# Decoder layer on 8 cores: the far part of the scan by per-head stationary operands in PSUM, score products on GpSimd

**Profile.** The page is one execution under the profiler, slowest core; times in us unless marked ns, Lnnn a source line. Parts: engine busy times, 40 slices in busy tenths (PEclk is TensorE's granted clock), DMA queues, the critical chain, the costliest instruction groups (busy, mean ns, idle before and its releaser), DMA issues.

```text
span 394.1 us, 8333 instructions; the slowest of 8 cores (386.8 to 394.1 us)
## 1 busy us (share of the span) xinstructions
PE 349.7 (89%) x2814; PEld 272.0 (69%) x2814; DVE 327.9 (83%) x790; ACT 213.9 (54%) x586; POOL 118.4 (30%) x97
## 2 busy tenths in 40 slices
PE   1998898889989989999999999989878898999993
PEld 1898566688877777787878777777635366857750
DVE  3669999899999999999999999999977883654453
ACT  4655545787776667667657767666510551221110
POOL 0744225344334344334334434343101001000000
PEclk9999899999999999999999999999999997559997
DMA  7998451299888799999987986999960000000000
GB/s 197 330 331 169 167 209 59 27 344 273 234 285 242 237 257 288 236 246 309 269 242 244 292 283 220 244 262 218 252 259 2 1 2 0 2 0 1 2 0 13
DMA packets 27221, 71.42 MB, mean 181 GB/s; under 512 B 3910, under 2 KB 4042, under 8 KB 26664
## 3 DMA queue, kind: packets, MB, share of 16 engines
q1 hardware_dynamic: 27180, 70.90, 62.8%
HBM read 70.72 MB, written 0.16 MB: 180 GB/s over the span
## 4 chain that ended last, share of the span: by engine, by line
DVE 43%; issue 27%; PE 9%; ACT 1%; DVEq 1%; POOL 0%; POOLq 0%
DVE v L111 19%; DVE m_xs L1154 8%; DVE m_x_dt L1161 3%; PE bank L930 3%; DVE m_yg L1197 2%; DVE m_y L1190 2%; DVE m_yw L1209 1%; DVE acc L1218 1%; DVE m_y_off L1183 1%; PE bank L891 1%; DVE m_gate L1177 1%; DVE m_nib_dn L1225 1%; PE bank L941 1%; PE bank L968 1%; PE bank L951 1%
## 5 line engine op out<-in xcount | busy, mean ns | idle before, releaser
L1406 POOL TENSOR_TENSOR w_lo<-raw_w,w_hi 128x512 fp32r<-128x512 f32 x61 | 80.3, 1317 | 123.0 <-ACT w_hi L1021 123.0
L111 DVE SCALAR_TENSOR_TENSOR v<-bank,first,v 128x256 f32<-128x256 f32 x192 | 91.5, 476 | 5.1 <-PEq L173 0.7
L104 PE MATMUL bank<-x_hi,w_hi 128*128 128x260 f32 x256 | 78.2, 305 | 14.0 <-issue 12.6
L104 PEld LDWEIGHTS bank<-x_hi,w_hi 128*128 128x128 f32 x256 | 48.2, 188 | 40.1 <-issue 38.9
L106 PE MATMUL bank<-x_hi,w_lo 128*128 128x260 f32 x256 | 72.4, 283 | 0.0
L105 PE MATMUL bank<-x_lo,w_hi 128*128 128x260 f32 x256 | 72.4, 283 | 0.0
L1041 ACT ACTIVATE m_xs<-v 128x256 f32<-128x256 f32 x64 | 26.7, 418 | 59.9 <-DVE v L111 59.7
L106 PEld LDWEIGHTS bank<-x_hi,w_lo 128*128 128x128 f32 x256 | 48.3, 189 | 0.0
L105 PEld LDWEIGHTS bank<-x_lo,w_hi 128*128 128x128 f32 x256 | 48.2, 188 | 0.0
L1154 DVE SCALAR_TENSOR_TENSOR m_xs<-m_xs,v 128x256 f32<-128x256 f32 x64 | 45.1, 705 | 0.8 <-ACT m_xs L1041 0.8
L1364 DVE SCALAR_TENSOR_TENSOR m_yw<-bank,late,m_yw 128x64 f32<-128x64 f32 (+1 forms) x88 | 20.6, 276 | 28.2 <-ACT m_yw L1133 28.2
(11 more groups left out here) (220 smaller groups left out, 728.1 us busy)
## 6 DMA issues: line engine op xcount, KB each, us to landing
raw_w<-in_w_main SPq DMA_DIRECT2D x64, 512.0 KB, 7.2
m_raw_o<-in_w_out SPq DMA_DIRECT2D x52, 256.0 KB, 7.4
raw_w<-in_w_pair SPq DMA_DIRECT2D x8, 512.0 KB, 11.1
csb<-cs_rows SPq DMA_DIRECT2D x16, 256.0 KB, 7.0
raw_w<-in_w_out SPq DMA_DIRECT2D x6, 512.0 KB, 15.1
m_w_dn<-in_q_dn SPq DMA_DIRECT2D x10, 256.0 KB, 10.0
q_gu<-in_q_gu SPq DMA_DIRECT2D x4, 344.0 KB, 13.2
p_wk<-in_wk_t SPq DMA_DIRECT2D x1, 1024.0 KB, 15.2
```

The costliest lines, as they stand in the source:

```text
L104: nc.tensor.matmul(out, w_hi, x_hi, start=first, stop=False)
L111: return nc.vector.scalar_tensor_tensor(out=v[:, 0:n], in0=pre[:, PAD - lag:PAD - lag + n], scalar=conv_w[:, col, TAPS - 1 - lag:TAPS - la ...
L1406: nc.gpsimd.tensor_tensor(w_lo[:, n % HALVES, :], raw_w[:, slot(n), HID:], w_hi[:, n % HALVES, :].bitcast(F32), ALU.subtract).then_inc(S[" ...
```

**Starting point.**

| | before |
|---|---|
| median of 3 runs | 400.01 us (399.72 to 402.65) |
| the profiled execution | 395.94 us, span of its slowest core 394.1 us |
| TensorE matmul busy | 349.7 us, 89% |
| VectorE busy | 327.9 us, 83% |
| ScalarE busy | 213.9 us, 54% |
| GpSimd busy | 118.4 us, 30% |
| from 150 to 200 us: TensorE, VectorE, ScalarE, GpSimd busy | 47.55, 48.78, 34.65, 20.26 us of 50 |
| the same stretch: DMA share, rate | 0.98, 273 GB/s |
| silu on VectorE (L1154), 64 times | 406 / 416 / 1522 ns, least, median, most |
| the chain that ended last | VectorE 43%, issue 27%, TensorE 9% |

**Computes.**

```python
proj = hidden_states @ in_proj_w.T
gate, xBC, dt = jnp.split(proj, [INTER, INTER + CONV_DIM], axis=-1)
xBC = silu(causal_conv4(xBC) + conv_b)
x, Bm, Cm = jnp.split(xBC, ...)
dt = clip(softplus(dt + dt_bias), 0.001, 100);  A = -arange(1, H + 1);  cs = cumsum(dt * A)
Lmat = where(tri, exp(cs[l] - cs[s]), 0)
Ydiag = einsum('bclhn,bcshn->bchls', C, B) * Lmat  @  (x * dt)
Yoff  = C @ prev_state * exp(cs)          # what lies before the chunk
y = Ydiag + Yoff + x * D
yg = y * silu(gate)
out = (yg * rsqrt(mean(yg**2 per group) + eps)) * norm_w @ out_proj_w.T
```

**Change tried.** In each quad the exponential of the far decays is taken for all heads and tokens by ScalarE (`far_decays`), multiplied by the group's undecayed scores on GpSimd (`far_scores`), and used as a stationary operand of its own for each head, accumulated into the same PSUM region as the own part. The separate far region of the bank, its scaling (`decay_off`) and its addition (`add_off`) on VectorE are gone, as is the table `e_tok`; `gate_y` reads PSUM. The product of the own scores (`scores`) moves from VectorE to GpSimd.

```diff
@@ prologue, ScalarE
-                    for j in range(2):
-                        rows_j = slice(j * OWN, j * OWN + OWN)
-                        nc.scalar.activation(K["e_tok"][rows_j], bank_tok[rows_j, 2 * P:3 * P]
-                                             .rearrange("p (k j u) -> p k j u", j=2, u=2)[:, :, j, :], ACT.Exp)
@@ main
-    y_off, y = sb("y_off", [P, QUAD * OWN]), sb("y", [P, QUAD * OWN])
+    far = sb("far", [P, 2, QH, OWN])
@@ sync, load_decays
                 reach(sp, S["arg"], QH * (q - 1))
+                reach(sp, S["far_e"], q - 1)
@@ tensor, scan
                 pe.wait_ge(S["score"], q + 1)
+                pe.wait_ge(S["far"], q + 1)
                 pe.wait_ge(S["xd"], 2 * k + 2)
                 if pair == 0:
-                    reach(pe, S["y"], q)
+                    reach(pe, S["yg"], q)
...
-                for u in range(2):
-                    o = pair * P + u * HEAD_DIM
-                    for j in range(2):
-                        nc.tensor.matmul(bank_y[rows[j], o:o + HEAD_DIM], score[:, q % 2, 4 * pair + 2 * j + u, :],
-                                         x_dt[:, k % 2, j, 0, u * HEAD_DIM:u * HEAD_DIM + HEAD_DIM], start=False,
-                                         stop=(u == 1), skip_group_check=True)
-                for j in range(2):
-                    ins = nc.tensor.matmul(bank_y[rows[j], OFF_AT + pair * P:OFF_AT + pair * P + P],
-                                           K["cb"][:, q // 2, 1, :], x_dt[:, k % 2, j, 1, :], start=True, stop=True,
-                                           skip_group_check=True)
+                for s, decayed in enumerate((score, far)):
+                    for u in range(2):
+                        o = pair * P + u * HEAD_DIM
+                        for j in range(2):
+                            ins = nc.tensor.matmul(bank_y[rows[j], o:o + HEAD_DIM], decayed[:, q % 2, 4 * pair + 2 * j + u, :],
+                                                   x_dt[:, k % 2, j, s, u * HEAD_DIM:u * HEAD_DIM + HEAD_DIM], start=False,
+                                                   stop=(s == 1 and u == 1), skip_group_check=True)
@@ scalar
+            def far_decays(q):
+
+                act.wait_ge(ld_cs[q % 2], 16 * (q // 2 + 1))
+                reach(act, S["scan"], 2 * q - 2)
+                nc.scalar.activation(far[:, q % 2], csb[:, q % 2], ACT.Exp).then_inc(S["far_e"], 1)
...
+                if at(p, 2, QUAD) is not None:
+                    far_decays(at(p, 2, QUAD))
                 if at(p, 3, QUAD) is not None:
                     decays(at(p, 3, QUAD))
@@ vector: scores, decay_off and add_off are gone, with their calls
             def gate_y(q):
-                dve.wait_ge(S["y"], q + 1)
+                dve.wait_ge(S["scan"], 2 * q + 2)
...
-                nc.vector.tensor_tensor(yg[:, q % 2], y[:], gate[:, q % 2], ALU.mult).then_inc(S["yg"], 1)
+                nc.vector.tensor_tensor(yg[:, q % 2], bank_y[:, 0:QUAD * OWN], gate[:, q % 2], ALU.mult).then_inc(S["yg"], 1)
@@ gpsimd
+            def scores(q):
+
+                pool.wait_ge(S["e"], q + 1)
+                reach(pool, S["scan"], 2 * q - 2)
+                nc.gpsimd.tensor_tensor(score[:, q % 2], e[:, q % 2], repeat(K["cb"][:, q // 2, 0, :], QH), ALU.mult)\
+                    .then_inc(S["score"], 1)
+
+            def far_scores(q):
+                pool.wait_ge(S["far_e"], q + 1)
+                nc.gpsimd.tensor_tensor(far[:, q % 2], far[:, q % 2], repeat(K["cb"][:, q // 2, 1, :], QH), ALU.mult)\
+                    .then_inc(S["far"], 1)
...
             for p in range(STEPS):
+                if at(p, 3, QUAD) is not None:
+                    far_scores(at(p, 3, QUAD))
+                if at(p, 4, QUAD) is not None:
+                    scores(at(p, 4, QUAD))
                 if at(p, -AHEAD) is not None and p > 0:
                     low(p + AHEAD)
```

More of the change, by code:

```diff
@@ L701, in main @@
     S = {n: sem("m_" + n) for n in (
-        "th silu tr x_dt xd scan arg e score g_th gate y_off y yg hot sq ss ms rstd yt yw o_mm acc dq_mm nib w_dn").split()}
+        "th silu tr x_dt xd scan arg e far_e far score g_th gate yg hot sq ss ms rstd yt yw o_mm acc dq_mm nib w_dn").split()}
     S["w_hi"], S["w_lo"], S["x_mm"] = K["hi_done"], K["lo_done"], K["x_mm"]
@@ L714, in main @@
         banks[7]
-    sum_bank, YT_AT, OFF_AT = banks[5], QUAD * OWN, QUAD * OWN
+    sum_bank, YT_AT = banks[5], QUAD * OWN
     STEPS = TILES + OUT_LAG - 1
@@ L1165, in weigh @@
                     .then_inc(S["x_dt"], 1)
[L1167 to L1172, removed]
             def gate_of(q):
@@ L1178, in gate_of, with gate_y @@
                                                op0=ALU.add, op1=ALU.mult).then_inc(S["gate"], 1)
-            def decay_off(q):
+            def gate_y(q):
                 dve.wait_ge(S["scan"], 2 * q + 2)
[L1183 to L1192, removed]
-                dve.wait_ge(S["y"], q + 1)
                 dve.wait_ge(S["gate"], q + 1)
@@ L1261, in _ @@
                     tap(p - 1, 1)
-                if at(p, 10, QUAD) is not None:
-                    decay_off(at(p, 10, QUAD))
                 if at(p, 2) is not None:
                     silu(p - 2)
-                if at(p, 10, QUAD) is not None:
-                    add_off(at(p, 10, QUAD))
                 if at(p, 1) is not None and p - 1 >= TAPPED:
                     tap(p - 1, 2)
-                if at(p, 4, QUAD) is not None:
-                    scores(at(p, 4, QUAD))
                 if at(p, 10, QUAD) is not None:
@@ L1441, in build @@
             acc=sb("acc", [P, HID]), w_tok=sb("w_tok", [P, TILES, 2, 2]), k_tok=sb("k_tok", [P, HEADS]),
-            e_tok=sb("e_tok", [P, PAIRS, 2]),
             cb=sb("cb", [P, GROUPS, 2, OWN]), k_t=sb("k_t", [P, KT, CTX]), feat=sb("feat", [P, KT, HID]),
```

**Forecast.** VectorE was taken to bound the 64-tile loop, with TensorE close behind and the limit after the change. TensorE's idle time, 11.5 us plus a little, gave 400.0 - 12 = 388 us, range 381 to 399.

**Effect.** Faster: a run takes 3.6% less time than it did.

| | before | after |
|---|---|---|
| median | 399.87 us (399.66 to 402.65, 4 runs) | 386.95 us (382.56 to 388.22, 4 runs) |
| ratio, 95% interval | | 0.9635 [0.9527, 0.9743] |
| the profiled execution, span of its slowest core | 395.94, 394.1 us | 382.56, 380.8 us |
| loop: first to last transposition of x, median of 8 cores (least, most) | 206.0 us (205.1 to 206.9) | 195.45 us (193.8 to 198.4) |
| eight steps of the loop (two quads) in its middle | 27.7 us | 25.5 us |

The kernel is 3.7% faster by the ratio; the two medians lie 12.9 us apart, 3.2%. The loop gained 10.55 us, and what follows it takes the same time as before. The other 2.4 us of the 12.9 are within the interval of the ratio (about 4 us to each side). In some executions the cores of one half of the chip run slower and the time is a few us longer; medians and ranges include these, ratios do not.

A forecast was written before the change was run, and what follows sets the result against it.

The forecast's parts named there:

- What is freed on VectorE: Loop, each quad: scores 1.64 us, far scaling and adding 0.42 each, gating from 0.78 to about 0.42; together 2.8 of 13.4.
- GpSimd's price: Loop: two added multiplications a quad, 1.3 us each; at most one longer VectorE wait a quad, under 1.3 us.
- The strongest way to the other side: No VectorE turn between GpSimd operations: two silus a quad wait 1.3 us more, TensorE held 0.4; 406 us (slower over 1%: 0.09).
- TensorE's price: Loop: two 128-column products a pair become four of 64, 274 and 220 ns each, mostly latency; TensorE loses almost nothing.
- TensorE as the new limit: Loop: VectorE's need falls to 11 to 12 us a quad, so TensorE becomes the limit.
- The sum of 12 us: Loop: TensorE's idle time, 5.4% of 213 us or 11.5 us, plus a little hidden in modelled matmul ends, is the gain.

**Why the prediction came true, and which of its steps did not.**

**The main cause.** VectorE's list set the pace of the loop, at 97.6% busy, and moving the product of the own scores to GpSimd freed it. With this move alone the kernel took 384.5 us and its loop, from the first to the last transposition of x, 195.65 us; with the whole change 386.95 and 195.45, against 399.9 and 206.0. The far part in PSUM with the scores left on VectorE took 393.7 us and 200.1. What the loop gained is time in which TensorE stood before the first product of a tile. From the start of the operation ahead of that product to its own start these places took 0.58, 0.82, 0.29 and 1.02 us in eight steps of the kernel before (eight tiles, two quads), together 2.7, and 0.03, 0.03, 0.03 and 0.33 after the change, together 0.4; eight steps fell from 27.7 to 25.5 us (medians of 8 cores, middle of the loop).

**What is freed on VectorE: right, and a little more.** Forecast were 2.8 us of a 13.4 us quad: the scores at 1.64 us, scaling and adding of the far part at 0.42 each, and the gating, from 0.78 to about 0.42. The gating measured 0.416 us. VectorE's need was 13.5 us of a quad that takes 13.85 in the loop's middle (13.4 is the mean over the whole loop). It was forecast to fall to 11 to 12 us, with a longer wait behind GpSimd in it, and fell to 10.5 (82.6% of 12.75 us), as that wait did not come.

**Why the scores were so dear.** In the trace before their median was 1.64 us. GpSimd was forming the low half of the weights then. Both of their operands lie in SBUF. A low half and the scores beside it, kernel before, core 2; and the last scores of the loop, with GpSimd idle from 277.99 to 286.53 us:

```profile
159.20 1.28 POOL L1406 TENSOR_TENSOR w_lo<-raw_w,w_hi 128x512 fp32r<-128x512 f32 x1 [2.25 <-ACT w_hi L1021]
159.38 1.65 DVE L1171 TENSOR_TENSOR m_score<-m_e,cb 128x512 f32<-128x512 f32 x1
...
284.31 0.68 DVE L1171 TENSOR_TENSOR m_score<-m_e,cb 128x512 f32<-128x512 f32 x1
```

So about 1 us of the 1.6 was waiting, and the move took that off too. The Trainium skill, "SBUF — State Buffer", section "Who interferes with whom", says that a VectorE tensor_tensor with both inputs in SBUF contends with GpSimd's reads. Its section "SBUF: two separate sides" says that of two such instructions the one that starts first keeps the shared ports for the whole instruction, and the other blocks. The trace agrees, also for the silu (0.42 us alone, up to 1.52 us).

**GpSimd's price: right in size on GpSimd, too high on VectorE.** The products were put at 1.3 us and took 1.29 and 1.35. One longer silu wait a quad was expected; instead the mean silu fell from 779 to 617 ns in the loop's middle, because fewer silus met a low half (8 of 31 in place of 11 of 29), and none there met one of the new products. In the first and last quads some did, five to seven in the whole loop of a core, and waited 0.3 to 0.9 us each. Cutting both products from eight heads to one left the eight steps at 25.5 us, so they cost nothing. The strongest way to the other side, that VectorE would get no turn between two GpSimd operations in a row, did not happen: a silu caught by a low half ran as soon as that ended, 0.28 us after it, and the far scores behind took 1.45 us in place of 1.28. The Trainium skill, "Perfetto Trace Analysis", section "Optimizing Scalar/DVE Operations", warns that moving work between VectorE and GpSimd might not help, as they share an SBUF read port; here the move of the scores alone took 3.4% off.

**TensorE's price: right.** Two products of 128 columns became four of 64 for each pair. From the scan's start to that of the gate product 0.72 us passed before (155.66 to 156.38) and 0.73 after (155.30 to 156.03).

**TensorE as the new limit: right for three of four pairs of tiles.** It went from 94.6% to 99.3% busy. With 46 fewer transfers or much less GpSimd work eight steps stayed at 25.5 us. Two changes to the new kernel show which engine sets what. The distances are those between the transpositions of x, one for each pair of tiles, in us, medians of 8 cores:

| | the four distances in eight steps | sum |
|---|---|---|
| kernel before | 6.85, 6.78, 6.62, 7.41 | 27.7 |
| kernel after | 6.09, 6.56, 6.09, 6.76 | 25.5 |
| one of 12 products a tile left out on TensorE | 5.85, 6.37, 5.85, 6.75 | 24.8 |
| gating product done four times on VectorE | 6.09, 6.56, 6.09, 8.03 | 26.8 |

Less TensorE work shortens three of the four, and in the fourth TensorE only waits longer, 0.57 us in place of 0.33; more VectorE work lengthens only the fourth. There VectorE has 1.9 us of work that comes once in eight steps, and it still sets the time.

**The sum of 12 us: right in total, by two errors that cancel.** The step that failed is "what can be had is TensorE's idle time: 5.4% of 213 us is 11.5 us, plus a little". Too little was put in: a modelled matmul end hides part of the wait behind it, so the profile named 1.6 us of idle time in eight steps where the start-to-start times above say 2.3, and a quad fell by 1.1 us, from 13.85 to 12.75. Over the first 28 of the loop's 31 distances that made 14.25 us (189.2 to 174.95). And the loop's end, which the sum did not look at, took 3.5 us back: the last three distances went from 16.4 to 19.95 us. There the weights for the output product land late (the last transfer took 15.2 to 19.6 us over the cores, 11.0 to 15.9 before), and TensorE waits for them. With these weights loaded for the first 6 tiles only, 46 transfers fewer, the last three distances took 14.2 us and the loop 189.3, so waiting for late transfers was the cause there. 14.25 less 3.5 is near the 10.55 us by which the loop shrank; the remaining 2.4 of the 12.9 between the medians have no place that these runs show. That the total met the forecast of 12 is luck.

**What stays open.** In steady state the scores' move brings eight steps from 27.7 to 25.9 us and the far part takes off 0.4 more, but this has no measurable share in the time (384.5 and 386.95 us, intervals overlap). The traces of these two kernels show where it goes: over the first 28 distances the far part gains 1.7 us (176.6 to 174.95), over the last three it loses 1.6 (18.35 to 19.95). That the late transfers are the reason is argued, not shown for this pair of kernels. Why they land later, with the rate hardly higher, is open too.

**What to carry to other kernels.**

Where two engines are 98% and 95% busy, what is freed on the first is worth only what the second has to spare: take the second's own period as the floor and don't add up the savings of the parts. An average over unequal stages hides which engine sets which: measure the distances one by one, as here one pair of tiles in four is still set by the engine that has 17% to spare on average. Modelled matmul ends hide idle time, so the gap that a profile names is a lower bound. When a loop gets faster, ask which transfers it now overtakes, above all at its end. And before costing an operation by its mean, compare its least and median duration: here more than half of the dearest operation was waiting for GpSimd, so moving it paid more than its own work.

**What the runs showed of the hardware that was not expected.**

- A VectorE operation held by a GpSimd operation gets its turn before the next one in GpSimd's list, though that one is ready: the silu ended 0.28 us after the first, and the second took 1.45 us in place of 1.28. On core 1 this happened nine times in the loop; the second operation, far scores or a low half, took 1.45 to 1.48 us.
- Less GpSimd work didn't shorten the silu: with products of 0.32 and 0.42 us in place of 1.29 and 1.35 its mean was 700 ns in place of 617, as 12 of 31 silus met a low half in place of 8 of 31.
- With 30% less moved (198 in place of 284 GB/s, 150 to 250 us) the 8 cores ran the loop within 0.2 us of each other, 189.2 to 189.4; with all transfers they spread from 193.8 to 198.4 us.
- A rise of the mean rate from 254 to 262 GB/s to 268 to 270 (8 cores, 75 to 285 us) came with a rise of the median landing of 256 KB from 6.1 to 7.8 us to 7.9 to 12.3, and of the last one from 11.0 to 15.9 us to 15.2 to 19.6.
